# The first batch's x loaded as two tiles on two queues instead of one transfer behind the identity

**Profiler page.** One profiled execution on the slowest core, in us unless ns is written; L12 is line 12 of the kernel. 1 busy time (PEld: TensorE's weight loads), 2 busy tenths in 40 slices (PEclk: granted clock), 3 DMA queues, 4 the chain that ended last, 5 costly groups with the idle time before them and its releaser, 6 DMA issues.

```text
span 305.2 us, 6126 instructions
## 1 busy us (share of the span) xinstructions
PE 292.0 (96%) x2109; PEld 270.5 (89%) x2109; DVE 246.9 (81%) x459; ACT 206.3 (68%) x484; POOL 147.5 (48%) x115
## 2 busy tenths in 40 slices
PE   8579899999999999999999999999999999999896
PEld 2468788999998999999999999999999999999794
DVE  3899897959979587978979677987988767997945
ACT  3789968869446877568465886668464886848441
POOL 1697998393591536035391615234292534335030
PEclk9979999999999999999999999999999999999999
DMA  7993452023030010122030020132030001120231
GB/s 218 346 311 102 168 141 81 1 71 70 5 71 2 1 55 18 39 69 62 9 71 0 0 51 20 34 71 52 19 71 0 0 25 46 34 71 26 48 71 35
DMA packets 23247, 19.72 MB, mean 65 GB/s; under 512 B 3008, under 2 KB 21952, under 8 KB 23232
## 3 DMA queue, kind: packets, MB, share of 16 engines
q1 hardware_dynamic: 23232, 19.53, 24.1%
HBM read 18.22 MB, written 1.31 MB: 64 GB/s over the span
## 4 chain that ended last, share of the span: by engine, by line
PE 78%; DVE 13%; DMA 6%; issue 2%; ACT 1%; POOL 0%; SPq 0%; DVEq 0%
PE banks L1005 20%; PE banks L1007 19%; PE banks L1006 19%; PE banks L1170 8%; PE banks L1121 6%; PE banks L1084 4%; DMA inv_row<-inverse_rows 3%; DMA inverse_rows<-row_inv_t 2%; DVE rot L737 1%; DVE rot L738 1%; DVE qt L739 1%; DMA x_sb<-in_L_attn_x_dram 1%; DVE p L694 1%; DVE wv_lo L680 1%; DVE neg_max L757 1%
## 5 line engine op out<-in xcount | busy, mean ns | idle before, releaser
L374 POOL TENSOR_TENSOR qt<-qt,rot 128x512 f32<-128x512 f32 x32 | 41.0, 1287 | 57.6 <-DVE qt L739 57.6
L391 POOL TENSOR_TENSOR ot_lo<-heads_t,ot_hi 128x512 fp32r<-128x512 f32 x30 | 38.6, 1288 | 40.6 <-ACT ot_hi L512 40.6
L772 DVE TENSOR_TENSOR pt_lo<-banks,pt_hi 128x512 fp32r<-128x512 f32 x48 | 32.2, 681 | 17.6 <-ACT pt_hi L505 17.6
L482 ACT ACTIVATE p<-banks,neg_max 128x256 f32<-128x256 f32 x64 | 29.7, 490 | 18.6 <-DVE neg_max L757 18.6
L1005 PE MATMUL banks<-xt_hi,wq_hi 128*128 128x256 f32 x128 | 37.1, 290 | 3.1 <-POOL wq_lo L363 2.4
L1005 PE MATMUL banks<-wo_hi,ot_hi 128*128 128x256 f32 x128 | 37.6, 294 | 0.3 <-DVE ot_lo L806 0.3
L505 ACT CAST pt_hi<-banks 128x512 fp32r<-128x512 f32 x48 | 28.3, 597 | 12.1 <-PE banks L1121 11.8
L1007 PE MATMUL banks<-xt_hi,wq_lo 128*128 128x256 f32 x128 | 36.3, 283 | 0.0
L1006 PE MATMUL banks<-xt_lo,wq_hi 128*128 128x256 f32 x128 | 36.3, 283 | 0.0
L1007 PE MATMUL banks<-wo_hi,ot_lo 128*128 128x256 f32 x128 | 35.9, 281 | 0.0
L1006 PE MATMUL banks<-wo_lo,ot_hi 128*128 128x256 f32 x128 | 35.9, 281 | 0.0
(11 more groups left out here) (132 smaller groups left out, 934.9 us busy)
## 6 DMA issues: line engine op xcount, KB each, us to landing
inv_row<-inverse_rows SPq DMA_DIRECT2D x16, 512.0 KB, 5.0
x_sb<-in_L_attn_x_dram SPq DMA_DIRECT2D x4, 256.0 KB, 5.9
wd<-in_L_ffn_w_gate_dram SPq DMA_DIRECT2D x2, 512.0 KB, 6.0
inv_row<-in_L_attn_w_aq_dram SPq DMA_DIRECT2D x2, 512.0 KB, 8.4
wd<-in_L_ffn_w_down_dram SPq DMA_DIRECT2D x1, 1024.0 KB, 5.0
stage<-in_L_attn_w_ao_dram SPq DMA_DIRECT2D x2, 512.0 KB, 5.2
out_dram<-x_sb SPq DMA_DIRECT2D x3, 256.0 KB, 2.2
p<-in_L_attn_w_ak_dram SPq DMA_DIRECT2D x1, 512.0 KB, 4.3
```

What stands on the lines that cost most here:

```text
L374: pool.tensor_tensor(target, target, rot[:, i], ALU.add).then_inc(rope_done, 1)
L391: pool.tensor_tensor(ot_lo[:, t], heads_t[:, t], ot_hi[:, t].bitcast(F32), ALU.subtract).then_inc(o_ready, 1)
L482: e = act.activation(p1[:, h], s1[:, h // 2, h % 2 * T:(h % 2 + 1) * T], ACT.Exp, bias=neg_max[:, 1, h:h + 1], accum_out=row_sum[:, g % 2, ...
L772: dve.tensor_tensor(pt_lo[:, j], tp[(5 * g + j) % 2].rearrange("p (h q) -> p h q", h=H), pt_hi[:, j].bitcast(F32), ALU.subtract).then_inc( ...
```

**Old kernel.**

| What | Before |
|---|---|
| Median of 3 runs | 306.49 us (306.25 to 306.49) |
| Profiled execution, its own time | 306.97 us |
| Its span in the trace | 305.2 us |
| Mean granted TensorE clock | 0.994 of full |
| TensorE (PE) busy | 292.0 us, 96% of the span |
| VectorE (DVE) busy | 246.9 us, 81% |
| ScalarE (ACT) busy | 206.3 us, 68% |
| GpSimd (POOL) busy | 147.5 us, 48% |
| TensorE in 0 to 7.6, 7.6 to 15, 15 to 22, 22 to 30, 30 to 38 us | 6.17, 3.65, 5.48, 7.22, 7.02 us busy |
| SyncE's first issue (identity) | at 0.74 us |
| wq_hi, ScalarE, first queries' weight | from 10.76 us, when the weight lands |
| wg_hi, first wu_hi, second wu_hi, ScalarE | from 12.10 (when its weight lands), 14.05, 16.02 us, the last for 2.11 us |
| One product of 256 columns, TensorE | 0.28 us; 0.41 us between 15.9 and 19.3 us |
| Granted clock in 7.6 to 15, 15 to 22, 22 to 30 us | 1.00, 0.76, 1.00 |
| First gate product | at 22.06 us, after 1.5 us of waiting for wu_lo |
| TensorE in 46 to 280 us | 233.86 of 234 us busy |

**Computes.**

```python
def reference(x, w_aq, w_ak, w_av, w_ao, w_gate, w_up, w_down):
    xn = _layernorm(x, axis=-1)                  # x: (4, 256, 256)
    return x + _attn(xn, w_aq, w_ak, w_av, w_ao) + _ffn(xn, w_gate, w_up, w_down)

def _attn(x, w_aq, w_ak, w_av, w_ao):
    q = _rope(einsum('bim,ghmd->bghid', x, w_aq))
    k = _rope(einsum('bim,gmd->bgid', x, w_ak))
    v = einsum('bim,gmd->bgid', x, w_av)
    p = softmax(causal(einsum('bghid,bgjd->bghij', q * D ** -0.25, k * D ** -0.25)))
    return einsum('bghim,ghdm->bim', einsum('bghij,bgjd->bghid', p, v), w_ao)

def _ffn(x, w_gate, w_up, w_down):
    h = silu(x @ w_gate) * (x @ w_up)
    return sparsify_2to4(h) @ w_down             # of each 4 in a row, the 2 of largest magnitude are kept
```

**Change tried.** The transfer of both tiles of batch 0 (`load_x(0)`, 256 KB, second in SyncE's program) becomes two of 128 KB. SyncE issues tile 0 before anything else, then the identity. ScalarE issues tile 1 on its own queue, first in its program. Each has its own semaphore, and VectorE waits for the second ahead of the second tile's statistics. The other batches keep `load_x`.

```diff
+        second_tile_loaded = sem("second_tile_loaded")
...
+            def load_first_tile():
+                sp.dma_start(x_sb[:, 0, 0], x_view[0, :, 0]).then_inc(x_loaded[0], 16)
+
...
             def first_batch():
+                load_first_tile()
                 load_identity()
-                load_x(0)
                 load(K_W)
                 load_tables()
...
+            def load_second_tile():
+                act.dma_start(x_sb[:, 0, 1], x_view[0, :, 1]).then_inc(second_tile_loaded, 16)
+
...
             def first_batch():
+                load_second_tile()
                 split_hi(K_W)
                 xt_high(0)
...
                     if i % TT == 0:
                         dve.wait_ge(x_loaded[i // TT], 16)
+                    if i == 1:
+                        dve.wait_ge(second_tile_loaded, 16)
                     last = dve.bn_stats(stats[:, i], x_sb[:, i // TT, i % TT])
```

**Estimate beforehand.** The prediction took the first 15 us as bounded in turn by x's arrival, weights' arrival and GpSimd's splits. Its terms summed to 0.1 to 0.5 us gained, taken as 0.3 us: 306.2 us, range 305.4 to 306.9 us.

**After the run.** The edit hardly moved the run time (+0.26%).

| What | Before | After |
|---|---|---|
| Median, runs of both side by side | 306.68 us (20 runs, 306.25 to 308.75) | 307.63 us (20 runs, 306.77 to 308.68) |
| Ratio after to before, 95% interval | | 1.0026 [1.0014, 1.0038] |
| Profiled execution, its own time | 306.97 us | 307.03 us |
| Its span | 305.2 us | 305.2 us |
| TensorE, VectorE, ScalarE, GpSimd busy | 292.0, 246.9, 206.3, 147.5 us | 291.1, 247.4, 206.3, 147.6 us |

The change makes the kernel slower by 0.26%, about 0.8 us (0.4 to 1.2 us by the interval). The times of the two kernels overlap widely. The traced execution of after is one of its quick ones, 0.6 us under its median, and that of before is 0.3 us over its own; so the two spans are alike, and the pair of traces shows the cause but not the full size.

The account below looks back on a forecast made before the run.

Parts of the forecast that it names:

- x would come 0.4 to 0.8 us earlier: At the kernel's start: x issued at the first slots of SyncE and ScalarE brings VectorE's statistics forward 0.4 to 0.8 us.
- this gain ends at a wall: Before the first queries (15.03 us) and gate products (22.06 us): GpSimd's wq_lo and wu_lo hold them, so earlier x barely helps.
- the weight load issued at 1.66 us keeps its time: First weight's load on SyncE: its time stays, since two SyncE issues still stand before it.
- half of x leaves the queue ahead of the weights, 0 to 0.3 us: Weight loads at the start: with half of x gone from ahead of them, they gain an estimated 0 to 0.3 us.
- The step that led the wall back over the cast of the queries' weight: First queries at 15.03 us: their wait goes back over wq_lo and wq_hi (10.76 us) to a weight's landing, unmoved by x.
- The warned-of way to slower: TensorE idles over 3 us before the queries; the 1.2 GHz stretch lasts or hits gate products: about 307.2 us; slower 0.17.
- the 0.5 us: Keys on TensorE: VectorE's xt_lo ends about 0.5 us earlier, so keys start near 9.1 instead of 9.66 us.

**Why the prediction missed.**

The cause, outright: the change gets x to VectorE 0.6 to 0.8 us sooner, but the weights behind it land later, and from the second weight on GpSimd works without a pause until the gate products can start. In one trace of the changed kernel ScalarE's cast of the second weight, the first heads' projection, starts at 9.24 us and in another at 10.47 us, where it was 8.99 us; in all eight traces, of seven kernels that differ only in their first loads, the first gate products follow that cast by 13.03 to 13.18 us and the end follows those by 282.85 to 283.35 us. The kernel went from 306.68 to 307.63 us, ratio 1.0026 [1.0014, 1.0038].

Right:

- That x would come 0.4 to 0.8 us earlier: 0.83 us in one trace, 0.58 us in the other.
- That this gain ends at a wall: the queries wait for GpSimd to make the low part of their weight (wq_lo), and the gate products for that of the up weight (wu_lo). In the changed kernel TensorE waits for the same two.

Wrong, and decisive:

- The step "the weight load issued at 1.66 us keeps its time". Its issue did keep it. Its landing did not: the cast of it (wk_hi) starts at 6.48 and 6.70 us instead of 5.95 us. The prediction took the issue time for the landing time.
- The term "half of x leaves the queue ahead of the weights, 0 to 0.3 us" earlier. The sign was wrong. Before the change the DMA engines were full of x's 256 KB while the weight's stream got going, and the weight followed without a gap: 0.50 MB moved from 3 to 4.5 us. With x landed by 3.5 us they moved 0.23 MB there, and 0.69 instead of 0.80 MB by 5 us. 0.11 MB at the 336 GB/s of that stretch before is an estimated 0.33 us. The eighth of the second weight's 16 parts landed 0.38 us later in this trace (8.69 instead of 8.31 us) and 0.23 us later in the other (8.54 us).
- The step that led the wall back over the cast of the queries' weight (wq_hi, 10.76 us) to its landing, so that x would not move it. That cast was done at 11.81 us; GpSimd began wq_lo at 12.49 us, when it was done with the low part of the second weight (wo_lo, 10.12 to 12.52 us). So the wall goes back to the second weight's cast at 8.99 us, which needs that weight's landing (8.97 us) and ScalarE done with the transposed x (8.98 us).

That late weights are the cause, brought on by the order and the issue times of the first loads, and not the second queue, the early x or the clock, rests on four kernels. With only the order of x and identity turned on one queue the kernel took 307.84 us, ratio 1.0036 [1.0023, 1.0050], so no second queue is needed. With the change in full but the first weight issued ahead of the identity it took 306.88 us, 0.9994 [0.9980, 1.0008], with x just as early and both queues in use. With the kernel before and one more transfer of 64 KB ahead of the first weight, x untouched, it took 308.44 us, 1.0054 [1.0032, 1.0075]. And with x first, then the weight, then the identity, on one queue, it took 307.35 us, 1.0009 [0.9991, 1.0026], 0.5 us less than with the last two turned round, though these two intervals overlap a little. Above 307.4 us were 2 of 20, 7 of 29 and 5 of 23 runs of the kernel before, 21 of 30 of the changed one, and none of 12 with the first weight ahead of the identity.

The two queues as such brought no bandwidth. The Trainium skill's page "DMA: Bandwidth & Descriptors", section "Issuing engines are not separate DMA queues", says that transfers issued from different engines run on the same 16 DMA engines and that several issuers save only the time to initiate. The traces agree: x's two halves, both issued at 0.74 us on two queues, had landed at 3.46 us, and all of x in one transfer on one queue, issued at 0.75 us, at 3.57 us. With the identity put back first and tile 1 alone on the second queue, 0.22 MB moved from 3 to 4.5 us, as with one queue in the order x, identity, weight, and the kernel took 307.79 us, 1.0028 [1.0012, 1.0044].

The warned-of way to slower, a stretch at 1.2 GHz over the gate products, was not it. In the first trace of the changed kernel the granted clock is 1.00 throughout, and the products are late all the same (there ScalarE's cast of the transposed x, held back by the late end of the warm-up products, ends at 9.23 us, just as the second weight has landed at 9.22 us, so this trace alone does not tell the two apart); in the second ScalarE waits 2.08 us for the weight, and a slow stretch does lie there, but 1.44 of the 1.6 us stood before it. The keys did not gain the 0.5 us either (9.79 instead of 9.66 us, not 9.1), in the first trace since the warm-up products ended at 8.33 instead of 7.61 us, in the second, where they ended at 6.97 us, since the keys' weight came late. The queries still waited over 2.4 us for GpSimd in both, so the late keys did not hold them back.

Not all of the loss is the gap. When the second weight's cast began, 2.09 MB had been moved before the change (8.99 us), 2.06 MB in the first trace of after (9.24 us), but 2.38 MB in the second (10.47 us) and 2.32 MB in the order x, weight, identity (9.55 us): later loads had overtaken part of it. The page "DMA: Bandwidth & Descriptors" of the Trainium skill, section "Why a DMA increments its semaphore by 16 and not by 1", has each DMA engine that a transfer uses report on its own, the data being there only with all 16. The traces agree: the second weight's 16 increments come at separate times, and the last one sets the landing. In the order x, weight, identity 15 of them had come by 8.40 us and the last came at 9.53 us; in the second trace of the changed kernel 14 had come by 9.24 us and the last at 10.45 us. A lag of like size stands in the next weight (15 by 10.16 us and the last at 11.25 us in the order x, weight, identity). So the gap accounts for an estimated 0.2 to 0.4 us, by the eighth part, of the 0.8 us. The last part's lag behind the eighth was 0.53 us in one trace of the changed kernel and 1.91 us in the other, enough for the rest, but that the medians differ by it is not shown. Open is what makes one part lag, and whether the change makes it lag more often; before the change there is one trace (0.66 us).

It is also not shown that x's length is what prevented the gap before the change. With x first, then 64 KB of identity, then the weight, on one queue, x is as long and the gap is there; what differs is that x has landed by 3.57 instead of 4.12 us, with the weight issued at 1.75 instead of 1.66 us. What share the second queue had in the kernel with the identity first and tile 1 on ScalarE's queue is not separated, since half of x has left the space ahead of the weight there too. Nor was it tried why the first weight's stream starts thin where nothing long lies ahead of it.

**What to carry to other kernels.**

Where loads queue without a break, a load's landing depends on what the DMA engines have to do while it starts up: here a transfer moved away from in front of it made it later, not earlier. Before bringing one input forward, ask which landing ends the stage's last wait, and look at the DMA row for a gap that the move would open. A load lands with the last of its 16 parts, so the bytes moved do not tell its landing. A single trace pair can hide most of the effect; compare the profiled execution with the median of its kernel before its span is believed.

**What the runs showed of the hardware that was not expected.**

- The end of 18 identical warm-up products moved between 6.97 and 8.36 us over the eight traces, with the same start at 1.43 us. Products follow each other at 0.43 us at first and at 0.21 us later; in before the change came at about 5.7 us, in the first trace of after at about 7.3 us, and the granted clock reads 1.00 in this stretch in both. A warm-up counted in products is no fixed time.
- In the first trace of the changed kernel the first packets move at 1.76 us, 1.0 us after the first issue began (0.74 us) and 0.6 us after it ended (1.15 us). The page "DMA: Bandwidth & Descriptors" of the Trainium skill, section "Latency and other measured facts", has about 0.6 us for the first byte on this path. The trace agrees with it if the time is counted from the end of the issue. In the second trace they move at 2.27 us, 1.1 us after that end.
- A delay of 0.5 us in the issue of the first of a row of queued loads became 1.6 us at the second's landing in the one trace taken of it.
- The 16 parts of one 512 KB load do not land together: 8.04 to 8.97 us in before, 8.32 to 10.45 us in the second trace of the changed kernel, and where the last part lags in this load, it lags in the next one too.
